# Cached keys turned once per page, kept in device memory and fetched by page number

**Profiler page.** One profiled execution on the slowest core, in us unless ns is written; L12 is line 12 of the kernel. 1 busy time (PEld: TensorE's weight loads), 2 busy tenths in 40 slices (PEclk: granted clock), 3 DMA queues, 4 the chain that ended last, 5 costly groups with the idle time before them and its releaser, 6 DMA issues. The chain is left out here.

```text
span 1404.6 us, 29237 instructions
## 1 busy us (share of the span) xinstructions
PE 1303.5 (93%) x8896; PEld 1168.6 (83%) x8896; DVE 886.7 (63%) x2235; ACT 873.1 (62%) x2412; POOL 927.7 (66%) x1131
## 2 busy tenths in 40 slices
PE   3899999998899999998999999999899999999899
PEld 2788888887788888887878888888788889888887
DVE  7666666676575665556766667665667666666644
ACT  5666666665566666666666666666666666666640
POOL 6676677676677676667667667667677677667600
PEclk9899999999999999999999999999999999999999
DMA  6654444455554444444555444444555444444511
GB/s 224 213 179 133 144 125 136 131 160 176 161 173 135 141 152 125 147 138 138 181 166 175 129 143 126 124 147 142 168 168 181 134 150 138 140 144 135 159 54 60
DMA packets 73250, 207.09 MB, mean 147 GB/s; under 512 B 12176, under 2 KB 12464, under 8 KB 73008
## 3 DMA queue, kind: packets, MB, share of 16 engines
q0 software_dynamic: 40960, 134.25, 32.8%
q1 hardware_dynamic: 31392, 69.53, 15.2%
q10 hardware_dynamic: 816, 2.29, 0.5%
HBM read 195.77 MB, written 12.36 MB: 148 GB/s over the span
## 5 line engine op out<-in xcount | busy, mean ns | idle before, releaser
L1121 POOL DMA_INDIRECT kv_rows<-in_kv,step_idx x512 | 514.1, 1004 | 169.4 <-issue 141.0
L688 ACT ACTIVATE soft<-soft,min_all 128x544 f32<-128x544 f32 x256 | 191.5, 748 | 212.0 <-DVE min_all L882 144.6
L462 PEld LDWEIGHTS O<-pT,kv_rows 128*128 128x128 f32 x2048 | 260.5, 191 | 42.7 <-ACT pT L675 22.7
L462 PE MATMUL O<-pT,kv_rows 128*128 128x128 f32 x2048 | 273.8, 277 | 21.0 <-ACT pT L675 17.0
L882 DVE CUSTOM_DVE_ANT_0 soft<-SX,mask 128x544 f32<-128x544 f32 x256 | 184.7, 721 | 135.0 <-PE SX L181 117.6
L181 PE MATMUL SX<-kT,qT_hi 128*128 128x288 f32 (+1 forms) x1024 | 222.6, 306 | 8.7 <-issue 4.4
L898 DVE TENSOR_TENSOR oT_lo<-O,oT_hi 128x128 fp32r<-128x128 f32 x256 | 74.2, 290 | 207.8 <-ACT oT_hi L682 182.5
L675 ACT ACTIVATE pT<-PT 128x640 f32<-128x640 f32 x256 | 179.8, 702 | 36.0 <-PE PT L451 24.0
L1141 POOL TENSOR_TENSOR rstd<-meansq,minus_half 128x4 f32<-128x4 f32 (+1 forms) x96 | 105.4, 1098 | 123.8 <-DVE meansq L870 122.2
L181 PE MATMUL PROJ<-w_hi,x_hi 128*128 128x512 f32 x384 | 155.1, 404 | 26.7 <-DVE w_lo L822 16.3
L902 DVE TENSOR_TENSOR kT<-KT,kT 128x512 fp32r<-128x512 f32 x256 | 175.6, 686 | 4.9 <-ACT kT L647 2.8
(11 more groups left out here) (206 smaller groups left out, 2476.8 us busy)
## 6 DMA issues: line engine op xcount, KB each, us to landing
mask<-mask_rows SPq DMA_DIRECT2D x64, 272.0 KB
stage<-in_wqkv SPq DMA_DIRECT2D x22, 512.0 KB
x_raw<-in_xT SPq DMA_DIRECT2D x32, 256.0 KB
kv_rows<-in_kv,step_idx POOLq DMA_INDIRECT x512
stage<-in_wo SPq DMA_DIRECT2D x16, 512.0 KB
y_tile<-y_running SPq DMA_DIRECT2D x32, 256.0 KB
y_running<-y_tile SPq DMA_DIRECT2D x31, 256.0 KB
out<-kv_rows SPq DMA_DIRECT2D x8, 256.0 KB, 2.0
```

The costliest lines, as they stand in the source:

```text
L462: nc.tensor.matmul(O[:, 0:P], kv_rows[:, b, c, GK * D + h * D:GK * D + (h + 1) * D], pT[:, c * P:(c + 1) * P], start=c == 0, stop=False)
L688: nc.scalar.activation(probs[:, p % 2, 0:KEYS], scores[:, p % 2, :], ACT.Exp, bias=min_all[:, p:p + 1], scale=-1.0, accum_out=den[:, p:p + ...
L1121: G.indirect_dma_start(kv_rows[:, b, c, :], None, kv[:, :], bass.IndirectOffsetOnAxis(ap=step_idx[:, b * LC + c:b * LC + c + 1], axis=0)). ...
```

**Starting point.**

| | before |
|---|---|
| median of three runs | 1415.24 us (1411.58 to 1418.3) |
| the profiled execution | 1406.41 us, span 1404.6 us |
| TensorE matmuls busy | 1303.5 us, 93% of the span |
| TensorE weight loads busy | 1168.6 us, 83% |
| VectorE / ScalarE / GpSimd busy | 886.7 / 873.1 / 927.7 us |
| transfers | 207.09 MB, mean 147 GB/s |
| granted TensorE clock | 0.992 |

**Reference program.**

```python
B, S, HID = 32, 32, 512          # rows, new tokens, width
D, HQ, HK = 128, 32, 8           # 4 query heads to one key head
PAGES, PSIZE, NPP = 64, 32, 16   # 64 pages of 32 tokens; a row names 16 of them
q, k, v = x @ Wq.T, x @ Wk.T, x @ Wv.T
q, k = rope(rmsnorm(q, q_norm_w), pos), rope(rmsnorm(k, k_norm_w), pos)
kc = k_cache[block_table].reshape(B, 512, HK, D)      # cached keys and values by page number
vc = v_cache[block_table].reshape(B, 512, HK, D)
k_all, v_all = concat([kc, k], axis=1), concat([vc, v], axis=1)   # 544 keys
scores = where(valid, einsum('bqhd,bkhd->bhqk', q, repeat(k_all, 4)) * SCALE, -1e30)
o = einsum('bhqk,bkhd->bqhd', softmax(scores), repeat(v_all, 4))
x = x + o.reshape(B, S, HQ * D) @ Wo.T
x = x + base_and_experts(x)      # the second layer, once at the end
```

**Patch.** All keys of a group's 64 pages (two heads) are turned by TensorE in 8 units of 8 pages, four transposes of 128x128 each, copied out of PSUM by ScalarE, and stored by SyncE in device memory, one block of 32 KB a page (128 partitions x 256 B). The first group's units are turned at the start, those of the next group during the steps of the group before it, one unit a step (two in the first). `turn_keys` is gone. Each step fetches the 64 pages that its 4 rows name, one transfer a page, at an address that is read from a list in device memory into a register: 12 pages of a row by SyncE's queue, 4 by ScalarE's. ScalarE's rounding and VectorE's rest read the fetched pages in SBUF where they read PSUM. GpSimd's gathers take the values alone, 1 KB a token. The orders of SyncE's other loads, and of some of the first step's work, are rearranged around this.

```diff
-        kv_rows = sb("kv_rows", [P, ROWS, LC, 2 * GK * D])
+        v_rows = sb("v_rows", [P, ROWS, LC, GK * D])
+        k_pages = sb("k_pages", [P, ROWS, NPP, GK, PSIZE])
+        kn = sb("kn", [P, 2, GK * D])
+        pages = sb("pages", [1, ROWS * NPP], I32)
...
+        def unit_view(ps):
+            return ps.rearrange("p (h q s) -> p h q s", h=GK, q=UNIT_PAGES)
+
+        def unit_turned(u, startup):
+            if not startup:
+                return kn[:, :, :].rearrange("p c n -> p (c n)").rearrange("p (q h s) -> p q h s", q=UNIT_PAGES, h=GK)
+            return k_pages[:, u // 2, u % 2 * UNIT_PAGES:(u % 2 + 1) * UNIT_PAGES, :, :]
+
+
+        def unit_at(t, p):
+            if isinstance(t, int) and t == 0 and p == 2:
+                return 0
+            if p == 6 and not (isinstance(t, int) and t == TILES - 1):
+                return t + 1
+            return None
+
+
+        def fetch_page(eng, b, j, reg):
+
+            at = eng.snap(reg, min_val=0, max_val=(GROUPS * PAGES - 1) * PAGE_BYTES)
+            eng.dma_start(k_pages[:, b, j, :, :].rearrange("p h s -> p (h s)").bitcast(U8),
+                          kT_bytes[bass.ds(at, PAGE_BYTES)].rearrange("(d n) -> d n", d=D)).then_inc(kp_in[b], 16)
...
+            def load_list(i):
+
+                sp.dma_start(pages[:, :], page_dram[bass.ds(i, 1), :]).then_inc(sm["pages_in"], 16)
+
+            def read_pages(i, half):
+
+                sp.wait_ge(sm["pages_in"], (i + 1) * 16)
+                sp.nop(nofuse=True)
+                sp.reg_load(page, pages[0:1, half * 2 * NPP:(half + 1) * 2 * NPP]
+                            .rearrange("a (b j) -> a b j", b=2)[:, :, 0:SP_PAGES])
+
+
+            def load_pages(i, b):
+
+                sp.wait_ge(sm["kT_ready"], (i - 1) * PAIRS + b * GK + GK)
+                sp.nop(nofuse=True)
+                for j in range(SP_PAGES):
+                    fetch_page(sp, b, j, page[b % 2 * SP_PAGES + j])
+
+            def load_kn(n, g, u):
+
+                sp.wait_ge(sm["ku_stored"], n * 16)
+                sp.nop(nofuse=True)
+                sp.dma_start(kn[:, :, :], kv[bass.ds(g * TOKENS_CACHED + u * (2 * P), 2 * P), 0:GK * D]
+                             .rearrange("(c p) n -> p c n", p=P)).then_inc(sm["kn_in"], 16)
+
+            def store_unit(n, g, u, startup):
+
+                sp.wait_ge(sm["ku_ready"], n + 1)
+                sp.nop(nofuse=True)
+                src = unit_turned(u, startup)
+                sp.dma_start(kT_dram[bass.ds(g * PAGES + u * UNIT_PAGES, UNIT_PAGES), :, :].rearrange("q d n -> d q n"),
+                             src.rearrange("p q h s -> p q (h s)")).then_inc(sm["ku_stored"], 16)
...
+            for c in range(4):
+                sp.dma_start(v_rows[:, c, :, :], kv[c * 4 * P:(c + 1) * 4 * P, 0:GK * D].rearrange("(c p) n -> p c n", p=P)
+                             ).then_inc(kn0_in[c], 16)
...
+            sp.wait_ge(sm["list_ready"], GROUPS)
+            for half in range(2):
+                sp.dma_start(page_dram[half * 2 * TILES:(half + 1) * 2 * TILES, :].rearrange("(a t) n -> a (t n)", a=1),
+                             lists[half]).then_inc(sm["list_stored"], 16)
+            for u in range(UNITS):
+                store_unit(u, 0, u, True)
...
+            sp.wait_ge(sm["ku_stored"], 16 * UNITS)
+            for b in range(ROWS):
+                if b % 2 == 0:
+                    read_pages(0, b // 2)
+                for j in range(SP_PAGES):
+                    fetch_page(sp, b, j, page[b % 2 * SP_PAGES + j])
+                if b == 0:
+                    sp.wait_ge(sm["x_ready"], 1)
+                    sp.dma_start(x_raw[:, :, :], xT[1, :, :].rearrange("p (c n) -> p c n", c=KC)).then_inc(sm["xT_in"], 16)
+                    next_half(0, 6)
+                    next_half(0, 7)
+            sp.wait_ge(sm["pages_read"], 1)
...
+                if not final and not ending:
+                    u = 0 if fixed and t == 0 else t + 1
+                    load_kn(n_unit + u, g + 1, u)
+                if ending:
+                    sp.wait_ge(sm["ku_stored"], (g + 2) * 16 * UNITS)
+                if not last:
+                    read_pages(i + 1, 0)
+                    load_pages(i + 1, 0)
...
+                    load_pages(i + 1, 1)
...
-            def turn_keys(i, p):
-                b, h = p // GK, p % GK
-                n = i * PAIRS + p
-                if h == 0:
-                    pe.wait_ge(kv_in[b], (i + 1) * 16 * LC)
-                if not (isinstance(n, int) and n == 0):
-                    pe.wait_ge(sm["kT_ready"], n)
-                for c in range(LC):
-                    tr = nc.tensor.transpose(KT[:, c * P:(c + 1) * P], kv_rows[:, b, c, h * D:(h + 1) * D], ident[:, :])
-                tr.then_inc(sm["kT_done"], 1)
+            def turn_unit(ps, keys):
+                for h in range(GK):
+                    for c in range(2):
+                        at = (h * 2 + c) * P
+                        tr = nc.tensor.transpose(ps[:, at:at + P], keys[:, c, h * D:(h + 1) * D], ident[:, :])
+                tr.then_inc(sm["ku_done"], 1)
...
+                if h == 0:
+                    pe.wait_ge(kv_in[b], (i + 1) * 16 * LC)
                 cols = slice(h * D, (h + 1) * D)
                 for c in range(LC):
-                    nc.tensor.matmul(O[:, 0:P], kv_rows[:, b, c, GK * D + h * D:GK * D + (h + 1) * D], pT[:, c * P:(c + 1) * P],
+                    nc.tensor.matmul(O[:, 0:P], v_rows[:, b, c, h * D:(h + 1) * D], pT[:, c * P:(c + 1) * P],
...
+            for u in range(UNITS // 2):
+                first_unit(u)
             for half in halves:
                 proj(0, 0, half, 0)
+            for u in range(UNITS // 2, UNITS):
+                first_unit(u)
             for half in halves:
                 proj(0, 1, half, 0)
             turn_k(0)
-            proj(0, 2, halves[0], 0)
-            turn_keys(0, 0)
-            proj(0, 2, halves[1], 0)
+            for half in halves:
+                proj(0, 2, half, 0)
             turn_q(0, 0)
-            turn_keys(0, 1)
+
+            pe.wait_ge(sm["ku_ready"], UNITS)
             score(0, 0)
             turn_q(0, 1)
             score(0, 1)
-            turn_keys(0, 2)
...
-                    if p + 3 < PAIRS:
-                        turn_keys(i, p + 3)
-                    elif not last:
-                        turn_keys(i + 1, p + 3 - PAIRS)
+                    u = unit_at(t, p)
+                    if u is not None and not final:
+                        n = UNITS + g * UNITS + u
+                        pe.wait_ge(sm["kn_in"], (n + 1 - UNITS) * 16)
+                        pe.wait_ge(sm["ku_ready"], n)
+                        pe.nop(nofuse=True)
+                        turn_unit(KT[:, :], kn)
...
+            def read_pages(i):
+
+                act.wait_ge(sm["pages_in"], (i + 1) * 16)
+                act.nop(nofuse=True)
+                act.reg_load(page, pages[0:1, :].rearrange("a (b j) -> a b j", b=ROWS)[:, :, SP_PAGES:NPP])
+                act.sem_inc(sm["pages_read"], 1)
+
+            def load_pages(b, first, n):
+
+                for j in range(first, first + n):
+                    fetch_page(act, b, SP_PAGES + j, page[b * ACT_PAGES + j])
+
+            def take_unit(n, u, ps, startup):
+                act.wait_ge(sm["ku_done"], n + 1)
+                if not startup:
+                    act.nop(nofuse=True)
+                nc.scalar.activation(unit_turned(u, startup).rearrange("p q h s -> p h q s"), unit_view(ps), ACT.Copy
+                                     ).then_inc(sm["ku_ready"], 1)
+
 
...
-                act.wait_ge(sm["kT_done"], i * PAIRS + p + 1)
-                nc.scalar.activation(kT[:, p % SLOTS, 0, 0:L], KT[:, :], ACT.Copy).then_inc(sm["kT_hi_ready"], 1)
+                b, h = p // GK, p % GK
+                n = i * PAIRS + p
+                if h == 0:
+                    act.wait_ge(kp_in[b], (i + 1) * 16 * NPP)
+                if not (isinstance(n, int) and n < SLOTS):
+                    act.wait_ge(sm["min_ready"], CREDIT + n - SLOTS + 1)
+                nc.scalar.activation(kT[:, p % SLOTS, 0, 0:L].rearrange("p (j s) -> p j s", s=PSIZE), k_pages[:, b, :, h, :],
+                                     ACT.Copy).then_inc(sm["kT_hi_ready"], 1)
...
+            act.wait_ge(sm["ku_stored"], 16 * UNITS)
+            read_pages(0)
+            load_pages(0, 0, ACT_PAGES)
             take_kT_new(0)
+            take_qT(0, 0)
+            for b in range(1, ROWS):
+                load_pages(b, 0, ACT_PAGES)
+            take_block(0, 2)
...
+                def next_pages(p):
+                    if p == 0:
+                        if ending:
+                            act.wait_ge(sm["ku_stored"], (g + 2) * 16 * UNITS)
+                            act.nop(nofuse=True)
+                        read_pages(i + 1)
+                    if p % GK == 0:
+                        act.wait_ge(sm["kT_ready"], i * PAIRS + p + GK)
```

(136 more changed lines are left out.)

**Outcome.** Slower: a run takes 10.1% more time than it did.

| | before | after |
|---|---|---|
| median of ten runs | 1414.78 us | 1556.52 us (1551.09 to 1561.92) |
| ratio | | 1.1009, 95% interval 1.0982 to 1.1035 |
| the profiled execution's span | 1404.6 us | 1555.5 us |

The change made the kernel 10.1% slower: 142 us. All ratios are of undisturbed runs; one run of a later kernel, at 2409.14 us where its other three took 1449.19 to 1461.45 us, is left out of its ratio. First the page of the kernel after: busy times, the granted clock in 40 slices, and the DMA queues with packets, MB and share of the span of 16 engines. They answer to the earlier trace rows.

The account below looks back on a forecast made before the run. TensorE, busy 1303.5 of 1404.6 us, was taken to bound the kernel where the change acts. 1415 - 152 (transposes) + 32 (ScalarE's fetches) + 20 (later start) = 1315 us; predicted 1320 us, range 1265 to 1450.

Parts of the forecast that it names:

- SyncE's fetches had no term: Page fetches on SyncE's queue: no time added; all 2048 fetches counted as 262144 packets, about 53 ns available for each.
- ScalarE's 512 fetches: ScalarE's queue, 16 fetches a step: fit into 16 idle us, but delay copies TensorE awaits; 1 us a step, 32 us.
- The gain: TensorE's stream: 896 key transposes removed at 154 ns, 138 us, plus 14 us idle ahead, all on the path: minus 152 us.
- Both key roundings stay, of the same size: ScalarE's rounding and VectorE's rest of the keys in each step: unchanged in size, so no time added.
- The first scores come later: Kernel start: 2 MB of keys must first be turned, stored and fetched, an estimated 20 us more.
- The way to a slower kernel that the prediction named: DMA engines: 256 B packets at 65 ns set the pace, about 1510 us; chance of any slower kernel 0.29.

**Why the prediction was wrong.**

**The main cause.** The forecast was 1320 us, faster by some 7%; measured were 1556.52 us against 1414.78. The 2048 page fetches caused most of the loss: without them the changed kernel took 1.0205 times the kernel before, with them 1.1009, a difference of 0.080, or 114 us of 1415. Three quarters of it are SyncE's: with its fetches alone the kernel took 1503.52 us, with none 1413.79 us on the same chip, 90 us. What costs is mostly neither bytes nor packets but separate transfers, above all those whose address comes from a register. Of the 0.080, the same packets in one transfer a row and queue cost 0.009; as 2048 transfers from fixed addresses 0.017 more (1.0471); with register addresses 0.034 more (1.0808); with lists of page numbers loaded and read in every step 0.020 more (1.1009). These kernels ran on different chips, each beside the kernel before.

**The step that failed: SyncE's fetches had no term.** The prediction priced ScalarE's 512 fetches at 1 us a step, 32 us, in line with its copies. For ScalarE the size was right: taking its fetches and reads away brought 0.019, 26 us. SyncE's 1536 fetches were weighed only as traffic of the DMA engines. In the trace they fill 27 us of a step, and the loads of weights and keys stand behind them in the same queue. TensorE waited 14.9 us in three waits for a unit of keys (8 pages turned together) in the steps that open a group. The steps that open a group and the last two of each, in which that queue also loads weights, took 79 us of the 129 us by which the 32 steps grew. How the rest of SyncE's cost passes to TensorE stays open.

**The gain: 896 transposes at 154 ns, and the idle time ahead of them, all on the path, 152 us.** This term was about four times too large. The 154 ns are busy time of a group of overlapping matmuls; in the stream of the kernel before, the next work starts 0.36 us after the first of four transposes, 90 ns each. And TensorE's work was only just the longest chain: with three of four transposes left out and nothing else changed, the kernel took 0.9769 times as long, 32.5 us for 765 transposes, 42 ns each; for 896, about 38 us. TensorE's idle time rose to 126 us from 101 us in the trace of the kernel before, on another chip: much of the rest came back as waits.

**Both key roundings stay, of the same size.** This step of the prediction was wrong for VectorE. Its subtraction read one operand from PSUM and took 686 ns, never over 693. With both operands in SBUF it is held while GpSimd works: that one operand moved in the kernel before made its mean 880 ns and the kernel 1.0143 times as long, 20 us. The Trainium skill (SBUF — State Buffer, section "SBUF: two separate sides") says that a VectorE instruction with two SBUF inputs and a GpSimd instruction that reads SBUF share a pair of ports, that the one that starts first has the pair for the whole instruction, and that the other waits. The trace of that kernel agrees: a subtraction that started inside a GpSimd addition took 1.60 us and ended 0.56 us after it. In the changed kernel little of this is left: the subtraction took 717 ns in the mean, 877 without the fetches, and was over 750 ns in 22 of 256 cases against 46. So the 20 us belong to the kernel without fetches. The scaling of the probabilities, with input and output in SBUF in both kernels, rose from 588 to 683 ns; why wasn't tried.

**The first scores come later: 20 us.** The size was about right. ScalarE's first rounding of keys starts at 51.8 us, before at 27.6: 24 us; without fetches still at 43.9.

**The way to a slower kernel that the prediction named: packets of 65 ns that fill the DMA engines, 1510 us.** The direction came true, by another mechanism, so that was luck. The packets of ScalarE's queue took 18 ns each, the queues 53.5% of the DMA engines, and ScalarE's rounding never waited for a page.

**The sum, with what was measured.** Fewer transposes -38, VectorE's operand +20 and the start without the fetches +16 (43.9 - 27.6) make -2 us; the changed kernel without fetches was 0.0205, 29 us, slower. So about 30 us stay unexplained, in the part without fetches; the fetches' 114 us make up the rest of the 142. The parts were measured in different kernels, so they needn't add up. The lower granted clock (0.963, without fetches 0.973 to 0.984, before 0.991 to 0.996) is in these numbers and wasn't tried alone. The turning and storing of units inside the steps and the new orders of the queues weren't tried alone either. The traces say a little, by the starts of the steps against the kernel before: with fetches the three groups in which units are turned took 39.6, 36.1 and 34.7 us more, the last, in which none are, 18.3; without fetches, on another chip, 2.3, -3.8 and -5.3, the last -5.6. So units cost little by themselves, and may cost more beside fetches.

**What to carry to other kernels.**

Price transfers by their number on each queue that issues them, by what stands behind them in that queue, and apart for those addressed from registers; here bytes and packets told little. When a run is to price an instruction, look in its trace whether the instruction is there: a read whose result nobody used was gone. Before taking work off an engine that is 93% busy, read the stream's price of it from start to start, and ask which chain is next: here about half of even that price wasn't gained. Moving an operand from PSUM to SBUF isn't free for VectorE while GpSimd works.

**What was not expected of the hardware.**

A transfer of the same size cost more when its address came from a register. On SyncE's queue the twelve fetches of a row took 5.57 us with fixed addresses and 6.49 and 6.87 us with registers filled once, for the first step; the whole kernel took 1.0471 against 1.0808 times the kernel before. The steady pace hardly differs: from one fetch of a row to the next the median is 474 ns with fixed addresses and 492 ns with registers. The difference is in single pauses: more than 0.7 us passed in 30 of 1408 such steps with fixed addresses, and in 343 with registers, about one in four. What SyncE's queue does in these pauses the traces don't tell.

In the changed kernel VectorE's minimum over the scores began late after TensorE's last matmul of them, by 1.8 us in the median of 34 cases: waits without a named releaser rose from 15.9 to 83.2 us. Most of that stood as a wait for the scores before (117.6 us, now 50.8); all idle time ahead of the minimum rose from 135.0 to 162.8 us. With fixed addresses and no lists the unnamed waits were 8.1 us, with lists loaded and fixed addresses 14.6, with registers filled once 22.4, with SyncE's fetches alone, by registers read in every step, 84.7. What holds the signal is open.
